# A new order of cross-attention's tasks, eight heads to a unit in the feed-forward, and the context loaded between the two halves' key copies

### Which function is being tuned?

```python
# cross-attention, 16 heads of 16 channels; w8a8 quantises its input rows and weights to integers
q = w8a8(x, wq, bq); k = ctx @ wk.T + bk; v = ctx @ wv.T + bv
o = softmax(q k^T / 4 + mask) v
x = layernorm(x + w8a8(o, wo, bo))
# feed-forward: its own causal attention (16 heads of 16) only modulates the gate
attn = causal_attention(rmsnorm(x, ln1), Wq, Wk, Wv, Wo)
mod = 0.1 * tanh(attn @ A); h = rmsnorm(x, ln2)
gate = silu(h @ W_in.T + mod * (h @ A) @ B)
x = layernorm(x + (x + gate * (h @ W_up.T) @ W_down.T))
```

### Which lines change?

In cross-attention the table of tasks is rearranged. The turning of the row maxima (`mr`) uses a bank of `rowmax` in place of `unit`, the copies of the values (`vp`) go from VectorE to ScalarE without their bias, which is added to the output once a batch, and the last tile's exponential is one operation in place of two. The load of the next context is issued after the first half of the key copies, where it was ahead of them all. In the feed-forward's attention a unit has eight heads (eight units a group), in two buffers where there were three; its scores are four products on 32 rows each, every one for two heads, against two masked copies of the keys where there were eight. The product that adds the modulation to the gate is one product in rounded fp32 on three stacked copies of its operands.

```diff
@@ -709,30 +709,30 @@
     slots = {
         0: [("mh", 6), ("ct", 0, 0), ("ct", 0, 1), ("ml", 6)],
-        1: [("eo",), ("kp", 0, 0)],
-        2: [("mh", 7), ("kp", 0, 1), ("km", 0, 0)],
-        3: [("ml", 7), ("ct", 1, 0), ("ct", 1, 1), ("ex",), ("km", 0, 1)],
-        4: [("mh", 8), ("kp", 1, 0), ("ml", 8), ("ey",)],
-        5: [("mr", 1), ("mh", 9), ("kp", 1, 1), ("km", 1, 0)],
-        6: [("ml", 9), ("ct", 2, 0), ("ct", 2, 1), ("km", 1, 1), ("ez",)],
-        7: [("mh", 10), ("kp", 2, 0), ("ml", 10)],
-        8: [("mh", 11), ("kp", 2, 1), ("km", 2, 0)],
-        9: [("ml", 11), ("vp", 0), ("km", 2, 1)],
-        10: [("mh", 12), ("qq",), ("ml", 12)],
-        11: [("mr", 2), ("qx",), ("mh", 13), ("vp", 1), ("qp",)],
-        12: [("ml", 13)],
-        13: [("mh", 14), ("vp", 2), ("ml", 14), ("qs", 0)],
-        14: [("mh", 15), ("qs", 1), ("ma",)],
-        15: [("ml", 15), ("vp", 3)],
-        16: [("mh", 0), ("ml", 0)],
-        17: [("mr", 3), ("mh", 1), ("vp", 4), ("mf",)],
-        18: [("ml", 1)],
-        19: [("mh", 2), ("ml", 2)],
-        20: [("mh", 3), ("vp", 5)],
-        21: [("ml", 3)],
-        22: [("mh", 4), ("ml", 4)],
-        23: [("mr", 0), ("mh", 5)],
-        24: [("ml", 5)],
+        1: [("eo",), ("ct", 1, 0), ("ct", 1, 1), ("mh", 7), ("kp", 0, 0)],
+        2: [("ct", 2, 0), ("mh", 8)],
+        3: [("ml", 7), ("km", 0, 0), ("kp", 0, 1), ("ex",), ("ml", 8), ("kp", 1, 0)],
+        4: [("ey",), ("ct", 2, 1), ("mr", 1)],
+        5: [("km", 0, 1), ("mh", 9), ("ml", 9), ("kp", 1, 1), ("qq",), ("km", 1, 0)],
+        6: [("mh", 10), ("ml", 10), ("kp", 2, 0)],
+        7: [("km", 1, 1), ("kp", 2, 1)],
+        8: [("mh", 11), ("ml", 11), ("km", 2, 0), ("km", 2, 1), ("ez",), ("vp", 0), ("qx",), ("ma",)],
+        9: [("mh", 12), ("vp", 1)],
+        10: [("mr", 2), ("vp", 2)],
+        11: [("ml", 12), ("qp",), ("mh", 13)],
+        12: [("ml", 13), ("vp", 3), ("mh", 14), ("ml", 14)],
+        13: [("qs", 0), ("mh", 15), ("qs", 1)],
+        14: [("ml", 15), ("vp", 4)],
+        15: [("mr", 3), ("mh", 0)],
+        16: [("ml", 0), ("mh", 1)],
+        17: [("ml", 1)],
+        18: [("mh", 2), ("ml", 2)],
+        19: [("mh", 3)],
+        20: [("ml", 3), ("vp", 5)],
+        21: [("mh", 4), ("mf",), ("mr", 0)],
+        22: [("ml", 4), ("mh", 5)],
+        23: [("ml", 5)],
+        24: [],
     }
     ROUNDS = range(PAIRS + 1)
...
-    cur_order = [t for t in timeline if t[0] in ("u", "mr")]
-    top_order = [t for t in timeline if t[0] in ("mh", "ml", "eo", "ex", "ey")]
+    cur_order = [t for t in timeline if t[0] == "u"]
+    top_order = [t for t in timeline if t[0] in ("mh", "ml", "mr", "eo", "ex", "ey")]
...
-        bm = Banks(nc, sems, "ca_top", top_order, lambda t: int(t[0] == "ml"),
+        bm = Banks(nc, sems, "ca_top", top_order, lambda t: int(t[0] in ("ml", "mr")),
...
                 put(0, (0, 1, 2))
-                put(1, (0,))
                 repeat(0)
-                put(1, (1, 2))
+                if more:
+
+                    bn.wait_full(sp, ("ct", 2, C - 1), b)
+                    sp.sem_inc(sp_passed, 1)
+                    load_ctx(b + 1)
+                put(1, (0, 1, 2))
                 repeat(1)
...
-                if more:
-
-                    bn.wait_full(sp, ("ct", 2, C - 1), b)
-                    sp.sem_inc(sp_passed, 1)
-                    load_ctx(b + 1)
-                stack(b, par)
+                stack(b, par, more)
...
+                elif task[0] == "vp":
+                    bank = bn.bank(task)
+                    bn.wait_full(act, task, b)
+                    t = 2 * task[1]
+
+                    def v_out(r, n0, n1):
+                        return act.activation(
+                            vaug[0:r, par, t + n0:t + n1, :, 0:DH],
+                            ring[bank][0:r, n0 * D:n1 * D].rearrange("p (t h d) -> p t h d", t=n1 - n0, h=H), ACT.Copy)
+                    if rows(t + 1) == TL:
+                        v_out(TL, 0, 2).then_inc(bn.freed[bank], 1)
+                    else:
+                        v_out(TL, 0, 1)
+                        v_out(last_rows, 1, 2).then_inc(bn.freed[bank], 1)
...
-                t, s = 2 * (p % PER_QUAD), slice(2 * (p % 2), 2 * (p % 2) + 2)
+
                 bc.wait_full(act, ("u", p), b)
-                if rows(t + 1) == TL:
-                    act.activation(prob[:, s, :], unit[:, :, 0:QUAD * N], ACT.Exp).then_inc(bc.freed[0], 1)
-                else:
-                    act.activation(prob[:, s.start, :], unit[:, 0, 0:QUAD * N], ACT.Exp)
-                    act.activation(prob[0:rows(t + 1), s.start + 1, :], unit[0:rows(t + 1), 1, 0:QUAD * N],
-                                   ACT.Exp).then_inc(bc.freed[0], 1)
+                act.activation(prob[:, 2 * (p % 2):2 * (p % 2) + 2, :], unit[:, :, 0:QUAD * N], ACT.Exp)\
+                    .then_inc(bc.freed[0], 1)
...
                 if kind == "mr":
-                    g, bank = task[1], bc.bank(task)
-                    bc.wait_empty(pe, task, b)
+                    g = task[1]
+                    bm.wait_empty(pe, task, b)
                     pe.wait_ge(top_done, NQ * b + g + 1)
                     for j in range(QUAD):
-                        last = pe.transpose(unit[STACK:FULL, bank, :].bitcast(BF16)[:, j * N:(j + 1) * N],
+                        last = pe.transpose(rowmax[STACK:FULL, 2 * 512:3 * 512].bitcast(BF16)[:, j * N:(j + 1) * N],
                                             top_part[:, g * QUAD + j, :], ident_b[0:N, 0:N])
-                    last.then_inc(bc.filled[bank], 1)
+                    last.then_inc(bm.filled[bm.bank(task)], 1)
...
+                    chain.link(dve.tensor_tensor(o, o, bias_row[0:N, 1, :], ALU.add))
...
-    UNITS = G * NQ
-    assert T <= 512 and HC * DH == P
-
-
-    order = [("xt", c) for c in range(C)] + [("ht", c) for c in range(C)]
-    order += [("k", c) for c in range(C)] + [("q", c) for c in range(C)] + [("v", n) for n in range(G // 2)]
-    ups = {2 * n + 1: n for n in range(FC)}
-    for step in range(UNITS + 4):
+    UNITS = G * C
+    PAIRS = HC // 2
+    WIDE = 256
+    RS = 2 * 32 + R
+    assert T <= 512 and HC * DH == P and PAIRS == 4 and N <= WIDE and R <= 32
...
+    SCORES, RING = 8, 6
+    place = {t: n % RING for n, t in enumerate(before)} | {t: 4 + n % 2 for n, t in enumerate(during)}
+    place |= {t: (n + 4) % RING for n, t in enumerate(after)}
+    place |= {("s", u): SCORES for u in range(UNITS)} | {("o", b): RING + b % 2 for b in range(G)}
+    all_tiles = before + during + after + [("s", u) for u in range(UNITS)] + [("o", b) for b in range(G)]
+    low_before = [t for t in before if place[t] < 4]
...
+        scored = ctx.enter_context(nc.psum_tensor("ff_scored", [P, PAIRS, 512], F32))
+        ps = [scored[:, k, :] for k in range(PAIRS)]
+        ps += [ctx.enter_context(nc.psum_tensor(f"ff_ps{k}", [P, 512], F32))[:] for k in range(PAIRS, 8)]
+        bk = Banks(nc, sems, "ff", all_tiles, lambda t: place[t])
 
         ident = sb("ident", [P, P])
-        head_mask = sb("head_mask", [P, HC])
+        head_mask = sb("head_mask", [P, 2])
         causal = sb("causal", [N, N])
-        kz = sb("kz", [P, C, HC, T])
-
-        arriving = kz[:].rearrange("p c h t -> p (c h t)")
-        wq, wk, wv, w_in, w_up = (arriving[:, C * n0:C * (n0 + width)].rearrange("p (c n) -> p c n", c=C)
-                                  for n0, width in ((0, D), (D, D), (2 * D, D), (3 * D, F), (3 * D + F, F)))
+        kz = sb("kz", [P, C, 2, T])
...
+            for k in range(3):
+
+                sp.dma_start(a_w[:, :, 32 * k:32 * k + R], rows_of(A), allow_slow_non_contiguous=True).then_inc(w3_loaded, 16)
+                sp.dma_start(b_w[32 * k:32 * k + R, :], Bm).then_inc(w3_loaded, 16)
...
+                bk.wait_out(act, ("ua",), g)
+                act.activation(w_s[:], wT[:], ACT.Copy).then_inc(w_high, 1)
...
-                        b, quad = divmod(u, NQ)
-                        c = quad // C
-                        bank = bk.bank(("s", u))
+                        b, c = divmod(u, C)
                         if u == 0:
+                            bk.wait_all_out(pe, low_before, g)
                             for cc in range(C):
                                 bk.wait_out(pe, ("q", cc), g)
-                            pe.wait_ge(kz_done, H * (g + 1))
+                            pe.wait_ge(kz_done, 2 * C * (g + 1))
                         bk.wait_empty(pe, ("s", u), g)
-                        h0 = (quad * QUAD) % HC
-                        pe.matmul(ps[bank][0:N, 0:QUAD * N], qT[:, c, b * N:(b + 1) * N],
-                                  kz[:, c, h0:h0 + QUAD, b * N:(b + 1) * N], start=True, stop=True)\
-                            .then_inc(bk.filled[bank], 1)
-                        if step in ups:
-                            if ups[step] == 0:
-
-                                pe.wait_ge(w_lows, len(halves))
```

(103 more changed lines are left out.)

153 lines of the change are left out of this document (72 added, 81 removed).

### What did one profiled run look like?

How to read it: one execution, slowest core, us unless ns; L and a number is a source line. 1 busy time by engine, 2 the same in 40 slices (tenths; PEclk the granted TensorE clock), 3 DMA queues, 4 the chain that set the end, 5 groups by cost and what they waited for, 6 DMA issues and landing times. The chain is left out here.

```text
span 4114.0 us, 95372 instructions
## 1 busy us (share of the span) xinstructions
PE 3691.4 (90%) x34364; PEld 2671.0 (65%) x34364; DVE 2596.5 (63%) x6225; ACT 1596.1 (39%) x2842; POOL 648.8 (16%) x784
## 2 busy tenths in 40 slices
PE   7999999994899989989898998899899859999998
PEld 6988999993556655655655555565565636666665
DVE  4444444444677767767777777677777756666665
ACT  3222223221344544444444444444445433332322
POOL 0000000003011111101111011111111103332222
PEclk9999999997899999999999999899999979999999
DMA  2000000003546454654646555364554520000000
GB/s 94 13 13 12 9 7 8 12 9 76 95 90 106 90 103 84 109 94 82 108 80 111 91 97 101 73 113 89 95 102 93 93 60 5 13 12 17 15 12 13
DMA packets 121819, 256.97 MB, mean 62 GB/s; under 512 B 18564, under 2 KB 99276, under 8 KB 118364
## 3 DMA queue, kind: packets, MB, share of 16 engines
q1 hardware_dynamic: 113136, 243.95, 31.5%
q10 hardware_dynamic: 8300, 7.69, 0.7%
HBM read 99.79 MB, written 9.83 MB: 27 GB/s over the span
## 5 line engine op out<-in xcount | busy, mean ns | idle before, releaser
L1391 DVE CUSTOM_DVE_ANT_0 ca_rowmax<-ca_rowmax,ca_msk 100x1024 f32<-100x1024 f32 (+1 forms) x1024 | 929.2, 921 | 383.6 <-PE ca_rowmax L1159 377.1
L1097 ACT ACTIVATE ca_prob<-ca_unit 128x800 f32<-128x800 f32 x640 | 534.6, 835 | 558.7 <-PE ca_unit L1283 558.6
L1159 PE MATMUL ca_rowmax<-ca_ks,ca_qs 96*100 96x512 bf16 (+1 forms) x1536 | 518.6, 408 | 81.0 <-DMA ca_ks<-ca_ks 47.6
L1283 PEld LDWEIGHTS ca_unit<-ca_qs,ca_ks 99*128 99x128 bf16 (+1 forms) x6144 | 356.0, 100 | 212.2 <-issue 124.8
L1002 POOL TENSOR_TENSOR ca_key_part<-ca_key_rest,ca_key_part 128x512 bf16<-128x512 f32 (+1 forms) x192 | 211.5, 1102 | 1680.3 <-ACT ca_key_part L1064 1680.3
L1246 PE MATMUL ca_acc<-ca_prob,ca_vaug 128*17 128x100 f32 x12288 | 444.6, 258 | 21.1 <-issue 20.8
L1283 PE MATMUL ca_unit<-ca_qs,ca_ks 99*128 99x100 bf16 (+1 forms) x6144 | 439.4, 212 | 24.1 <-issue 15.3
L1141 PE MATMUL ca_ring<-ca_wvT,ca_ctxT 128*128 128x256 f32 (+1 forms) x1536 | 418.2, 419 | 0.9 <-ACT ca_qs L1075 0.6
L1141 PEld LDWEIGHTS ca_ring<-ca_wvT,ca_ctxT 128*128 128x128 f32 (+1 forms) x1536 | 314.9, 207 | 79.7 <-issue 17.8
L1132 PE MATMUL ca_ring<-ca_ctxT,ca_wkT 128*128 128x512 f32 (+1 forms) x768 | 346.1, 573 | 2.3 <-ACT ca_ctxT L1048 2.3
L1159 PEld LDWEIGHTS ca_rowmax<-ca_ks,ca_qs 96*100 96x100 bf16 x1536 | 154.7, 128 | 243.8 <-issue 173.1
(11 more groups left out here) (260 smaller groups left out, 6598.3 us busy)
## 6 DMA issues: line engine op xcount, KB each, us to landing
ca_ks<-ca_key_part SPq DMA_DIRECT2D x768, 90.2 KB, 4.1
ca_ks<-ca_ks SPq DMA_DIRECT2D x64, 722.0 KB, 5.7
ca_ctx<-in_ctx SPq DMA_DIRECT2D x32, 1408.0 KB
ca_ks<-ca_ks SPq DMA_DIRECT2D x64, 361.0 KB, 8.9
ca_msk<-in_mask_BxSxS_ff SPq DMA_DIRECT2D x32, 564.1 KB
sa_w_stage<-in_L_attn_w_qkv SPq DMA_DIRECT2D x12, 512.0 KB, 5.4
sa_x_in<-in_x ACTq DMA_DIRECT2D x8, 400.0 KB
sa_x_res<-in_x SPq DMA_DIRECT2D x8, 400.0 KB
```

Source lines behind the costliest of these rows:

```text
L1097: act.activation(prob[:, s, :], unit[:, :, 0:QUAD * N], ACT.Exp).then_inc(bc.freed[0], 1)
L1159: last = pe.matmul(rowmax[0:N, s0:s1], qs[0:STACK, par, h, :], ks[0:STACK, par, h, s0:s1], start=True, stop=True)
L1283: return pe.matmul(unit[0:rows(t0 + k), k, j * N:(j + 1) * N], ks[:, par, h, keys(k)], qs[:, par, h, :], start=(j == 0), stop=True, skip_g ...
L1391: dve.tensor_tensor_reduce(rowmax[0:N, s0:s1], rowmax[0:N, s0:s1], msk[:, par, s0:s1], 1.0, -3.0e38, ALU.add, ALU.max, top[:, bank, h:h + ...
```

### How fast was the old version?

| | |
|---|---|
| median of three runs | 4102.89 us (4095.11 to 4107.13) |
| the profiled execution | 4115.7 us, its span 4114.0 us |
| TensorE, VectorE, ScalarE, GpSimd busy | 90%, 63%, 39%, 16% |
| 1500 to 3000 us (cross-attention): TensorE, VectorE, ScalarE busy | 1348, 1065, 686 us |
| 3450 to 4000 us (feed-forward): TensorE, VectorE, ScalarE busy | 514, 350, 179 us |
| granted TensorE clock, 1500 to 3000 us and 3450 to 4000 us | 0.93 to 0.95, and 0.95 to 0.97 |

### Faster or slower?

Faster: a run takes 2.9% less time than it did.

The changed kernel took 3978.91 us (median of four runs, 3973.4 to 3990.2), the kernel before 4099.0 us in the four runs beside it (4088.2 to 4107.13). The ratio is 0.9712, 95% interval 0.968 to 0.9745: 120 us less. The forecast was 3940 us, 39 us too low.

The account below looks back on a forecast made before the run. The prediction took TensorE to bound both changed stages: 4103 - 96 (cross-attention) - 82 (feed-forward) = 3925 us. Since row strips might not overlap, it put the likeliest at 3940 us, range 3865 to 4030 us.

Parts of the forecast that it names:

- Its own sum: Whole kernel: 4103 - 96 (cross-attention) - 82 (feed-forward) = 3925 us; the likeliest was put at 3940 us.
- row strips: Feed-forward scores: four products on 32 rows each overlap as column strips do; -10 us a group, about -80 us.
- the 96 us forecast: Cross-attention: 3 us a batch gained from three TensorE waits, over 32 batches, -96 us.
- three waits of 102 us in 1500 us: Cross-attention, TensorE: maxima's turns behind exponential 42.7, row maxima behind key copies 32.0, query's turn behind quantisation 27.7 us.
- the first half's key copies go ahead of the context: Cross-attention: this order is aimed at the row maxima's wait for key copies, 32.0 us between 1500 and 3000 us.
- new waits will take some back: Cross-attention: allowance for new waits, so 3 us a batch is counted of the 4.9 us in three waits.
- The gate's product: Feed-forward's closing gate product: two records of 434 ns become one of about 341, eight a group, -34 us.
- about +4 us a group: Feed-forward: cost of single score banks, waits for values' copies and longer softmax operations; +32 us in all.
- Values' copies from VectorE to ScalarE: Cross-attention: moving the value copies between these engines touches neither engine's limit; no gain or loss counted.
- The rival: Feed-forward row strips run serially, two-deep softmax holds TensorE, rearranged maxima wait for VectorE: about 4180 us; chance of slower 0.06.

### Why was the prediction right in its direction and 39 us too low?

**The main cause of the gain.** The change made the kernel 120 us faster, 77 us by the cross-attention and 43 us by the feed-forward: with the old cross-attention and the new feed-forward the kernel took 4056.15 us, between 4099.0 before and 3978.91 after (by the traces 72 and 47). In cross-attention a batch's turn fell by 2.3 us. Some 1.3 of them are waits of TensorE that went away: the turning of the row maxima no longer waits in the scores' bank (put back there, the kernel took 4027.76 us, 49 us more), and the query's turn behind its quantisation (27.7 us in 1500 us) left the list of waits. The other 1.0 us is TensorE's busy time, 64.6 to 63.6 us a turn with the same records. In the feed-forward the gain is TensorE's own work: scores 113.7 to 41.6 us, the product that adds the modulation to the gate 55.6 to 19.6 us.

**Where the forecast was near by luck.** Its own sum was 3925 us; 15 us were put on it in case products on separate row strips don't overlap. They do overlap, so that sum was 54 us too low, and the allowance brought the forecast nearer for a reason that didn't hold. Its errors were also of both signs: without the context's new place the cross-attention would have given far more than the 96 us forecast, as the next paragraphs show.

**Cross-attention: three waits of 102 us in 1500 us, "4.9 us a batch", of which the forecast counted 3 us a batch as gained.** The mechanism was right in part: with the rearranged tasks and the context loaded first, as before the change, a batch's turn falls by 5.15 us (71.73 to 66.58). That this is near the 4.9 us of the three waits is a coincidence: TensorE's idle time falls by 3.3 us of it (7.1 to 3.8), its busy time by 1.9 (64.6 to 62.8) with the same records, while the granted clock over the turns goes from 0.94 to 0.96. The forecast had not counted any change of the busy time. With the whole change the turn falls by 2.33 us, 1.3 of them idle time where 3 were forecast, and the stage gives 77 us where 96 was forecast.

**The step that failed there: "the first half's key copies go ahead of the context" as one of the cures.** It is the one part that was found to cost. With the context ahead of all copies the kernel took 3885.91 us, 93 us less. The new place shortens the wait for key copies by 7.5 us in 1500 us (17.3 to 9.8), and lengthens the rest by far more. Worked out per turn, from the waits of the same 1500 us over 21.6 and 22.5 turns:

| us per turn | context first | the change |
|---|---|---|
| scores' wait that the view names "issue" | 0.83 | 2.97 |
| row maxima behind `eo`, VectorE's work on the output of the batch before | 0 | 0.78 |
| row maxima behind key copies | 0.77 | 0.45 |
| four other waits, for VectorE, ScalarE and "issue" | 1.82 | 1.27 |
| TensorE's busy time | 62.9 | 63.5 |
| turn | 66.58 | 69.40 |

The allowance "new waits will take some back" was 1.9 us a batch, and it was not worked out from any order of transfers. Of the 4.9 us only 1.3 came off the idle time, so 3.6 us stayed or came back.

**How the place costs.** The context and all key copies share one queue. Loaded between the halves, the context pushes the second half's copies and the small transfers behind them towards the next turn. That this lateness, rather than the context's own passage, does most of the harm is shown by a kernel with the context first and the second half's copies held back (and with them the small transfers behind): 3954.42 us, 68 of the 93 us. Some 25 us are left for the context's transfer in a busier stretch; no run isolated that. The place reaches TensorE as three waits. (1) VectorE's `eo` waits up to 3.74 us for the store of the previous output, TensorE behind it 16.8 us in 1500 us. (2) In 13 of 22 turns the first scores stand some 1.3 us, 17.8 us in all, while the mask's flag is read into a register of TensorE; read once only, the kernel took 3963.86 us, 15 less, and TensorE's idle time fell by 1.0 us a turn. (3) Waits, of up to some 8 us, during which a block of instructions lands, mostly 1.2 to 2.6 us before TensorE goes on; counted so in the trace they are 49.3 us in 1500 us, against 30.4 with the context first, 33.2 with the second half held, and 63.7 with the small transfers ahead of the context. So (3) hardly grows by the lateness alone. What it has more in the changed kernel than in the one with the second half held, 16 us in 1500 us, would be some 23 us over the 31 turns, about the 25 us that are left; that they are the same is not shown. Besides the waits, TensorE's busy time is 0.8 us a turn longer than with the context first, for the same records at a granted clock of 0.95 in place of 0.96; it is as long with the second half held (63.5 us). Curing (1) alone gives nothing: with the small transfers issued ahead of the context the `eo` wait was gone, and the kernel took 3989.98 us. Why the waits for blocks of instructions differ with the order of transfers is not shown, nor what the flag's read waits for; it coincides with issuing on the queue, which in five of the turns without the gap had ended 1.5 to 4.2 us before.

The Trainium skill, "Runtime: NRT & Kernel Launch", section "Instruction fetch mechanics", says that instructions come in blocks of 16 KiB by DMA. The trace agrees: the kernel before lists 267 instruction packets of 4.37 MB together on one queue, 16.4 KB each. That section calls such fetches mostly hidden. By number the trace agrees with that too: of 161 blocks that landed in the 1500 us of the changed kernel, most did so without such a wait, of which there were 15. But the few that show cost 30 to 64 us of the 1500 here.

**Feed-forward, row strips: right.** The forecast carried the overlap of column strips (46 ns a record) over to products on 32 rows each, though no row showed them. 512 records fill 41.6 us, 81 ns each where the mean time of one is 397: they overlap, 2.7 times the speed of before, -72 us where -80 was forecast. The Trainium skill, "TensorE: Matmul & The Clock Gate", section "Part 3: Packing small matmuls — row/col tiling", has 3.07 times for four row tiles of 32 rows and wider products; the trace agrees in kind and is somewhat below.

**The gate's product: right.** Forecast -34 us, measured 55.6 - 19.6 = 36.

**The step that failed in the feed-forward: "about +4 us a group" for single score banks and a softmax chain of twice-as-long operations.** It was 60 us over eight groups, 7.5 a group: 108 us saved in products, 48 in the stage. The first unit's chain of a group in the new kernel (start us, duration us, engine, operation [idle before]):

```profile
3638.80 0.60 PE L1824 MATMUL ff_scored<-ff_kz,ff_qT 32*100 32x200 f32 x8 [1.27 <-DVE ff_v L1973]
3639.46 0.99 DVE L1984 SCALAR_TENSOR_TENSOR ff_scores<-ff_scored,ff_causal 100x800 f32<-100x800 f32 x1 [1.21 <-PE ff_scored L1824]
...
3641.55 1.52 POOL L1655 TENSOR_TENSOR ff_shifted<-ff_scores,ff_top 100x800 f32<-100x800 f32 x1 [41.93 <-DVE ff_top L1988]
3643.11 0.88 ACT L1738 ACTIVATE ff_expd<-ff_shifted 100x800 f32<-100x800 f32 x1 [1.89 <-POOL ff_shifted L1655]
...
3644.01 0.99 DVE L1994 TENSOR_REDUCE ff_den<-ff_expd 100x8 f32<-100x800 f32 x1 [0.62 <-ACT ff_expd L1738]
3645.32 1.52 POOL L1664 TENSOR_TENSOR ff_prob<-ff_expd,ff_den 100x800 f32<-100x800 f32 x1 [0.32 <-DVE ff_den L1996]
3646.90 1.57 PE L1841 MATMUL ff_ps<-ff_ident,ff_prob 100*100 100x100 f32 x8 [2.59 <-POOL ff_prob L1664]
```

From scores to the turn of the probabilities it is 8.1 us, and GpSimd alone holds a unit for 2 x 1.525 = 3.05 us, where units now follow one another every 3.4 to 3.8 us in the middle of a group. With less work of its own, TensorE ran into this chain: its wait for the probabilities rose from 20.2 to 51.5 us. Most of that, 37 us, stands at the two ends of each group, in 16 waits of 2.1 to 2.6 us, where too little other work is left to cover the chain; within a group a unit mostly waits 0.2 to 0.6 us. All idle time together rose from 89.7 to 130.5 us, 41 of the 60; 11.2 us of it are new waits for the values' copies, which the forecast had named. The other 19 are busy time, which fell by 677.1 - 588.3 = 89 us instead of 108: the stage's granted clock fell from 0.93 to 0.88 of 2.4 GHz, and the stretches at the lower clock stand behind such waits. With GpSimd's two operations cut to half the heads the stage took 679.6 us instead of 718.8, so half of GpSimd's length is worth 39 us of the 60. The forecast read the size of the old wait (16.1 us in six groups) as that of the new; but a wait behind a chain grows when the work that covered it is taken away.

**Values' copies from VectorE to ScalarE: right,** as far as the waits show: in cross-attention no wait of TensorE for them appears, and VectorE and ScalarE stay below 70% and 55% busy there (1017 and 781 of 1500 us).

**The rival** that row strips run one after another, 4180 us, is answered by the 81 ns a record.

### What carries over to other kernels?

When a large load and several copies share one queue, the place of the load is a change of its own: price it by what stands behind it in the queue and by when that falls due in the next turn, not by the wait of the copy it lets pass (7.5 us won in 1500 us, 93 us lost in the whole). When an engine's work is cut, add up the chain of the other engines (here 8.1 us a unit, 3.05 of them GpSimd's) and set it against the work that is left to cover it, at the first and last units of a group above all, instead of scaling the old wait. When a wait goes or comes, look at the engine's busy time too: here, with the flag read once, half of the idle time saved went into the same records at a lower granted clock. And part a rearrangement into its independent moves before it is judged as one: here one of them hid 93 us of gain under a total that was still faster.

### What did the runs show of the hardware that was not expected?

- A wait of TensorE of a few us is followed by a stretch at a lower granted clock: 0.72 behind 3.9 us with little work, and 0.57 in another 8 us of the same group that begin with a wait of 2.13 us, where a full stretch between them had 1.00. The same eight records took 0.89 us ahead of that wait and 1.57 behind it. Halving GpSimd's operations, which touches no record of TensorE, took 20 us out of its 588 us busy time.
- The issue of a transfer on SyncE's queue gets longer when copies are under way: the context's two took 0.39 and 0.52 us ahead of the copies, 2.35 and 3.80 us behind twelve of them, and much the same in every turn between 1500 and 3000 us.
- A read of one register at the head of a turn left TensorE idle for some 1.3 us in 13 of 22 turns, in all of which SyncE was issuing transfers meanwhile; with the register read once only, these gaps were gone.
- GpSimd took 1525 ns for 100x800 elements with two inputs (one of them one value for each head, repeated), 853 for 100x400. The Trainium skill, "GPSIMD Engine Reference", section "3.1 Elementwise — side-by-side cycle accounting", has about 2.6 cycles an element at 1.2 GHz, from which I estimate 1733 ns for 800; the measured time is 12% less.
